# Folding the edge and node cells at the end of a sharded graph step, with the branch of the second path ahead of the last rows

**Profile.** The page is one execution under the profiler, slowest core; times in us unless marked ns, Lnnn a source line. Parts: engine busy times, 40 slices in busy tenths (PEclk is TensorE's granted clock), DMA queues, the critical chain, the costliest instruction groups (busy, mean ns, idle before and its releaser), DMA issues. The chain is left out here.

```text
span 865.5 us, 7180 instructions; the slowest of 8 cores (858.6 to 865.5 us)
## 1 busy us (share of the span) xinstructions
PE 670.1 (77%) x2812; PEld 238.1 (28%) x2812; DVE 93.7 (11%) x496; ACT 158.9 (18%) x227; POOL 185.1 (21%) x129
## 2 busy tenths in 40 slices
PE   3667667777676676786888887898888999979994
PEld 1112122222222121121222222332322333236742
DVE  0001002002001020020020100200200501011123
ACT  2000212112121212121121111121320244513211
POOL 3000212112121212121121211121320544514212
PEclk9888999999999999999999999899998999999976
DMA  8999999999999999999999999999999999999400
GB/s 279 340 340 322 343 341 330 340 340 338 341 338 340 341 344 335 333 340 340 329 340 337 340 341 338 302 336 352 336 336 343 304 334 346 340 341 298 181 0 16
DMA packets 39288, 271.72 MB, mean 314 GB/s; under 512 B 5648, under 2 KB 5968, under 8 KB 6480
## 3 DMA queue, kind: packets, MB, share of 16 engines
q1 hardware_dynamic: 39248, 271.20, 92.9%
HBM read 270.92 MB, written 0.26 MB: 313 GB/s over the span
## 5 line engine op out<-in xcount | busy, mean ns | idle before, releaser
L446 PE MATMUL ps<-ring,xh 128*64 128x512 f32 (+2 forms) x2048 | 493.6, 573 | 162.4 <-DMA ring<-in_rows 162.3
L446 PEld LDWEIGHTS ps<-ring,xh 128*64 128x64 f32 x2048 | 150.1, 142 | 480.0 <-DMA ring<-in_rows 265.4
L403 POOL TENSOR_TENSOR cnt<-cnt,sgn 128x1024 f32<-128x1024 f32 x64 | 151.4, 2366 | 512.7 <-ACT sgn L327 426.7
L327 ACT ACTIVATE sgn<-slab 128x1024 fp32r<-128x1024 f32 x64 | 67.6, 1057 | 400.9 <-issue 343.7
L577 DVE SCALAR_TENSOR_TENSOR y<-ps,xh 128x64 f32<-128x64 f32 x64 | 10.6, 221 | 665.4 <-PE ps L456 665.3
L512 PE MATMUL ps<-slab,xh 128*128 128x512 f32 x160 | 76.3, 600 | 0.0
L330 ACT ACTIVATE junk<-sgn 128x1024 bf16<-128x1024 f32 x64 | 67.7, 1057 | 2.0
L480 PE MATMUL ps<-slab,xh 128*64 128x512 f32 x96 | 52.8, 680 | 4.4 <-DMA slab<-in_slab 4.4
L338 ACT COPY sums_t<-ps 128x512 f32<-128x512 f32 (+2 forms) x16 | 8.5, 532 | 250.1 <-PE ps L446 250.1
L498 PE MATMUL ps<-sgn,parts 128*128 128x512 f32 x112 | 41.1, 448 | 15.5 <-DVE parts L608 15.5
L503 PE MATMUL ps<-slab,xh 128*64 128x512 f32 x96 | 49.0, 633 | 0.0
(11 more groups left out here) (101 smaller groups left out, 159.5 us busy)
## 6 DMA issues: line engine op xcount, KB each, us to landing
ring<-in_rows SPq DMA_DIRECT2D x224, 1024.0 KB, 15.8
slab<-in_slab SPq DMA_DIRECT2D x32, 1024.0 KB, 18.6
slab<-in_x SPq DMA_DIRECT2D x4, 512.0 KB, 16.2
out<-slab SPq DMA_DIRECT2D x2, 128.0 KB, 2.0
wie<-in_wie SPq DMA_DIRECT2D x1, 192.0 KB, 15.9
whh<-in_whh SPq DMA_DIRECT2D x1, 96.0 KB, 15.6
wihn<-in_wihn SPq DMA_DIRECT2D x1, 48.0 KB, 15.6
wT<-in_wT SPq DMA_DIRECT2D x1, 32.0 KB, 16.4
```

What stands on the lines that cost most here:

```text
L327: nc.scalar.activation(sgn[:, i % 2, :], slab[:, tile % SLAB, :], ACT.Sign).then_inc(s["sign_ready"], 1)
L403: nc.gpsimd.tensor_tensor(out=cnt[:, :], in0=cnt[:, :], in1=sgn[:, i % 2, :].bitcast(F32), op=ALU.add).then_inc(s["counted"], 1)
L446: ins = mm(acc(block_n)[HI if half else LO, :], xh[:, what, 0:D], ring[:, n % RING, at:at + width], start=first == (n, i), stop=end == (n, ...
```

**Starting point.**

| what | value |
|---|---|
| median of 3 runs | 868.78 us (863.74 to 871.55) |
| the profiled execution | 867.32 us; span 865.5 us |
| spans of the 8 cores | 858.6 to 865.5 us |
| TensorE matmul busy | 670.1 us (77%) |
| VectorE, ScalarE, GpSimd busy | 93.7, 158.9, 185.1 us |
| strips and slab loaded | 270.92 MB read from HBM |

**Task.**

```python
def step(x, adj):                                  # x 8192 x 64, adj 8192 x 8192
    outer = 0.01 * sum(x * (adj @ x), axis=1)
    h = layernorm(x + 1 - 0.1 * x - outer)         # x + first layer
    A = adj - diag(adj)
    plus, minus = (A > 0) @ h, (A < 0) @ h
    edge = gru_cell(concat(plus, minus), h, w_ih_e, w_hh_e, b_ih_e, b_hh_e)
    hw = h @ W
    att = softmax(where(A > 0, leaky(concat(plus @ W, minus @ W) @ a), NEG), axis=1)
    node = gru_cell((att * A) @ hw, h, w_ih_n, w_hh_n, b_ih_n, b_hh_n)
    d = diag(adj)
    return layernorm(h + d * edge + d * node)
# gru_cell: r, z = sigmoid(...); n = tanh(inn + r * hn); (1 - z) * n + z * h
```

**Modification.**

- `Quick` takes the place of `Post` on the first path. Columns 0 to 511 of a cell lie in partitions 0 to 63 and columns 512 to 1023 in 64 to 127, for the edge cell and the node cell each; the node cell's last steps are cut in two parts of 256 columns.
- The own part of the candidate gate (`hnf`), the rows' base and the scaled identities are made in the stream, at strips 184 to 190.
- The counts, the flag and two own-state gate products stand ahead of the last strip on TensorE. Flag and branch lie in the same block as the stream: VectorE, ScalarE, GpSimd and SyncE branch when the flag is made, TensorE behind the last strip and the turned last rows.
- The last tile is normalised by `normalise_last`, with no split of `h`; its sign product is an F32 product in partitions 0 to 63, beside the direct one in 64 to 127.
- Tiles that become ready before the end of block 13 follow each other at every second strip; before, those ready from strip 194 on followed at every strip.

```diff
-                follows(tile, 2 if ready[tile] < self.ends[11] + 3 else 1)
+                follows(tile, 2 if ready[tile] < self.ends[13] else 1)
...
+            if n == STRIPS - 1:
+                pe.wait_ge(s["xt_kept"], 1)
+                pe.wait_ge(s["factors_made"], 3)
+                pe.wait_ge(s["weighed"], plan.after(BLOCKS - 2))
+                pe.wait_ge(s["misses"], 1)
+                mm(missed, b["flag_f"][:, :], b["ones"][:, 0:1], start=True, stop=True).then_inc(s["misses"], 1)
+                post.count_products(pe)
+                pe.wait_ge(s["acc_copied"], BLOCKS - 1)
+                post.own_part(post.RE, 0, 0)
+                pe.wait_ge(s["flag_made"], 1)
+                post.own_part(post.ZE, 1, 0)
...
-        post.own_part(R(0), 0, 0)
-        turn_rows(BLOCKS - 1)
-        post.own_part(Z(0), 1, 0)
-        pe.wait_ge(s["ht_kept"], CHUNKS)
-        post.count_products(pe, counts)
-        pe.wait_ge(s["weighed"], plan.after(BLOCKS - 1))
-        post.own_part(R(1), 0, 1)
-        sign_products(plan.h_order[-1])
-        for c in range(CHUNKS):
-            h_chunk(plan.h_order[-1], c)
-        pe.wait_ge(post.s["counts_read"], 1)
-        post.own_part(Z(1), 1, 1)
-        post.tensor(pe)
-
-        pe.wait_ge(s["misses"], 1)
-        mm(missed, b["flag_f"][:, :], b["ones"][:, 0:1], start=True, stop=True).then_inc(s["misses"], 1)
+        pe.wait_ge(s["last_weighed"], 1)
+        mm(ps[:, SPARE_BANK, D:2 * D], sums_t[:, 0:P], b["minus_r"][:, :], start=True, stop=True).then_inc(s["last_turned"], 1)
+        with pe.If(some_negative(pe)):
+            stream_over(pe)
+            full.tensor(pe)
+        with pe.Else():
+            last_products(plan.h_order[-1])
+            post.tensor(pe)
...
+        def last_products(tile):
+
+            i = plan.h_index[tile]
+            slab_loaded(pe, tile)
+            pe.wait_ge(s["sign_ready"], 2 * i + 1)
+            pe.wait_ge(s["h_made"], plan.after(BLOCKS - 1))
+            for c in range(CHUNKS):
+                mm(ps[LO, S_BANK + c, :], xh[:, tile, D:], sgn[:, i % 2, BANK * c:BANK * c + BANK].bitcast(F32),
+                   start=False, stop=True, skip_group_check=True).then_inc(post.s["s_last"], 1)
+                mm(ps[HI, XT_BANK + c, :], xh[:, tile, D:], slab_cols(tile, c), start=False, stop=True,
+                   skip_group_check=True).then_inc(post.s["t_last"], 1)
...
+        def normalise_last():
...
+            nc.vector.tensor_tensor(out=sums_t[:, 0:P], in0=acc(n), in1=b["xt"][:, :], op=ALU.mult).then_inc(s["last_weighed"], 1)
+            dve.wait_ge(s["last_turned"], 1)
+            c.after(nc.vector.tensor_tensor(out=y[:, 0, :], in0=ps[:, SPARE_BANK, D:2 * D], in1=b["base_last"][:, :], op=ALU.add))
+            c.after(nc.vector.bn_stats(stats[:, 0, 0:6], y[:, 0, :]))
+            nc.vector.bn_aggr(stats[:, 0, 6:8], stats[:, 0, 0:6]).then_inc(s["averaged"], 1)
...
+        with dve.Else():
+            post.counts(dve)
+            normalise_last()
+            post.vector(dve)
...
+class Quick:
...
+    def own_part(self, bank, gate, cell, at=slice(0, BANK)):
+
+        for half in (LO, HI):
+            self.nc.tensor.matmul(self.b["ps"][half, bank, at], self.b["whh"][half, gate, D * cell:D * cell + D],
+                                  self.b["htf"][half, at], start=True, stop=False, skip_group_check=True)
...
+        edge(self.RE, 0, "edge_r")
+        edge(self.NE, 2, "edge_n", first=True)
+        for sub in range(self.SUBS):
+            self.own_part(self.RN[sub], 0, 1, self.part(sub))
...
+        edge(self.ZE, 1, "edge_z")
+        for sub in range(self.SUBS):
+            pe.wait_ge(s["scaled"], sub + 1)
+            node(self.RN[sub], 0, self.part(sub), "node_r")
+            node(self.NN[sub], 2, self.part(sub), "node_n", first=True)
+            if sub == 0:
+                pe.wait_ge(s["reset_e"], 1)
+                self.own_part(self.ZN, 1, 1)
+        node(self.ZN, 1, slice(0, BANK), "node_z")
...
+        for sub in range(self.SUBS):
+            pe.wait_ge(s["state_n"], sub + 1)
+            turn_back(self.nn[:, 1, :], sub, "ident_minus_half", end=True).then_inc(s["turned_back"], 1)
```

More of the change, by code:

```diff
@@ L241, in build_gnn @@
             wie=keep("wie", [P, 2, 3, D]),
-            whh=keep("whh", [D, 3, P]),
+            whh=keep("whh", [P, 3, P]),
+            biasf=keep("biasf", [P, 2, 2, 3]),
+            brzf=keep("brzf", [P, 2, 2]),
+            bhnf=keep("bhnf", [P, 2]),
+            base_last=keep("base_last", [P, D]),
+            minus_r=keep("minus_r", [P, D]),
             wihn=keep("wihn", [D, 3, D]),
@@ L255, in build_gnn @@
         )
+        b["hnf"] = b["slab"][:, 16, :].rearrange("p (c n) -> p c n", c=2)
+        b["xt"] = b["slab"][:, 19, 0:P]
+        b["htf"], b["ident_half"], b["ident_minus_half"] = b["ax"][:, 0:BANK], b["ax"][:, 4 * P:5 * P], b["ax"][:, 5 * P:6 * P]
         s = {n: sem(n) for n in (
@@ L259, in build_gnn @@
             "weighed outer_made based halves_summed averaged shifted rstd h_made h_high h_low "
-            "sign_ready counted s_done h_done x_done own_sums_kept diagonal_out ht_turned ht_kept "
+            "sign_ready counted s_done h_done x_done own_sums_kept diagonal_out ht_turned ht_kept hn_turned hn_kept "
+            "xt_turned xt_kept last_weighed last_turned last_chain factors_made "
             "misses flag_made").split()}
@@ L264, in build_gnn, with stream @@
         s["slab"] = [sem(f"slab_loaded{i}") for i in range(SLOTS)]
-        fast = Post(nc, a, b, s, sem, "f_", 1)
+        fast = Quick(nc, a, b, s, sem)
         full = Full(nc, a, b, s, sem)
         with nc.Block() as block:
[L268 to L273, removed]
+            stream(nc, block, a, b, s, fast, full)
+def stream(nc, block, a, b, s, post, full):
     plan = Plan()
@@ L279, in stream @@
     outer, y, stats, rs = b["outer"], b["y"], b["stats"], b["rs"]
-    counts = ps[:, SPARE_BANK:SPARE_BANK + 1, :]
-    missed = ps[0:1, R(0), 0:1]
+    missed = ps[0:1, ROWS_BANK, 0:1]
     def slab_loaded(eng, tile):
@@ L289, in acc, with some_negative, stream_over @@
         return ps[:, n % 2, 0:P * WIDTHS[n]]
+    def some_negative(eng):
+        eng.wait_ge(s["flag_made"], 1)
+        return eng.value_load(b["flag"][0:1, 0:1], min_val=0, max_val=1) > 0
+    def stream_over(eng):
+        eng.wait_ge(s["x_done"], TILES - EARLY)
+        eng.wait_ge(s["s_done"], TILES - 1)
+        eng.wait_ge(s["h_done"], TILES - 1)
+        eng.wait_ge(s["counted"], TILES)
+        eng.wait_ge(s["sign_ready"], 2 * TILES)
+        eng.wait_ge(s["h_made"], TILES)
+        eng.wait_ge(s["xt_kept"], 1)
+        eng.wait_ge(post.s["base_ready"], 2)
     @block.sync
@@ L310, in _ @@
             if n == weights_at - 8:
-                for name in ("wT", "a12", "wie", "whh", "wihn", "bias", "dnat"):
+                for name in ("wT", "a12", "wie", "whh", "wihn", "bias", "biasf", "dnat"):
                     sp.dma_start(b[name][:], a[name]).then_inc(s["weights_loaded"], 16)
-        post.sync(sp)
+        with sp.If(some_negative(sp)):
+            stream_over(sp)
+            full.sync(sp)
+        with sp.Else():
+            post.sync(sp)
     @block.scalar
@@ L340, in _ @@
         for n in range(STRIPS):
-            if n in plan.ends:
+            if n in plan.ends[:-1]:
                 keep_sums(plan.ends.index(n))
@@ L348, in _ @@
             if n == plan.ht_at:
-                for k in range(CHUNKS):
-                    act.wait_ge(s["ht_turned"], k + 1)
-                    nc.scalar.copy(ax[:, BANK * k:BANK * k + BANK], ps[:, SPARE_BANK, :]).then_inc(s["ht_kept"], 1)
+                act.wait_ge(s["ht_turned"], 1)
+                nc.scalar.copy(b["htf"][:, :], ps[:, SPARE_BANK, :]).then_inc(s["ht_kept"], 1)
+                act.wait_ge(s["biases_made"], 4)
+            for cell in range(2):
+                if n == plan.ht_at + 2 * cell + 2:
+                    act.wait_ge(s["hn_turned"], 2 * cell + 2)
+                    nc.scalar.activation(b["hnf"][:, cell, :], ps[:, SPARE_BANK, :], ACT.Identity,
+                                         bias=b["bhnf"][:, cell:cell + 1], scale=0.5).then_inc(s["hn_kept"], 1)
+            if n == plan.ht_at + 6:
+                act.wait_ge(s["xt_turned"], 2)
+                nc.scalar.copy(b["xt"][:, :], ps[:, SPARE_BANK, 0:P]).then_inc(s["xt_kept"], 1)
             for tile in plan.at(plan.sign_at, n):
@@ L359, in _ @@
                 nc.scalar.copy(b["va"][:, 1, 1:2], made[:, 0:1]).then_inc(s["weights_kept"], 1)
-                nc.scalar.copy(b["w2"][HI, :, :], made[HI, D:4 * D].rearrange("p (t d) -> p t d", d=D)
+                nc.scalar.copy(b["w2"][:, :, :], made[:, D:4 * D].rearrange("p (t d) -> p t d", d=D)
                                ).then_inc(s["weights_kept"], 1)
-        post.copy_sums(act, nc.scalar.copy, 0)
-        post.scalar(act)
+        with act.If(some_negative(act)):
+            stream_over(act)
+            full.scalar(act)
```

(104 more changed lines are left out.)

232 lines of the change are left out of this document (231 added, 1 removed).

**After the run.** New time over old: 0.9861, so faster.

The changed kernel takes 856.62 us (median of 10 runs, 855.0 to 860.48) against 869.27 us (10 runs) of the kernel before: ratio 0.9861, 95% interval 0.9835 to 0.9887. On the chip of the last experiments the same kernel measured 858.0 against 867.94 us, ratio 0.9884 (0.9866 to 0.9902). It is faster by 1.2 to 1.4%, 10 to 12.7 us.

A forecast was written before the change was run, and what follows sets the result against it. DMA was taken to pace the row stream, followed by a 48.8 us serial tail. Its parts, 11.1 to 10, 30.5 to 21 and 7.2 to 3 us, make 34 us, 14.8 less: 854 us, range 847 to 861.

The forecast's parts named there:

- The cells: Tail behind the last tile's products: cells, normalisation and flag fall from 30.5 to 21 us through the folded layout.
- The clock: Risk in the tail: a granted clock of 0.66, as behind 820 us, may take as much as 1 us.
- The last tile: First tail part, until the last tile's products are through: 11.1 to 10 us, including 3 us delay and 1 us branch.
- The end behind the result: Last tail part, behind the flag: 7.2 us of block end, second branch and exit become 3 us, only the store.
- The strongest way to the other side: Tail: two jumps wait for code, up to 7.2 us each, moved products add 3: 871 us; chance of over 1% slower 0.02.
- The late tiles: Row stream before the tail: spacing late tiles at every second strip may give back 1 us.

**Why the prediction was right on the time, and where a step missed.**

The time was forecast at 854 us, 14.8 us less; it is 856.62 us, 12.7 us less (9.9 us less on a second chip). The main cause of the gain is that TensorE's work in the last serial stage shrank: from the logits to the result it is busy for 24 to 25 us before and 14.1 to 14.5 us on seven of eight cores after, and the stage falls from 29.0 to 21.1 us (mean of eight cores). The rest is the end behind the result, 7.7 to 2.6 us. No other stage became shorter. With the branch put back into its second block the tail was still 8.9 us shorter than before, and the kernel 7.5 us faster; with the early branch alone, nothing folded, it was 1.1 us slower. Part of the 8 us came through a higher clock that the sum had not counted on, which is luck, as told below.

- **The cells, forecast at 30.5 to 21 us: right in size.** Counted as the sum counts it, from the end of the last tile's products to the flag, the mean before is 30.7 us; after, to the result, it is 21.1 us, and 20.5 to 20.8 us on seven cores. Two of the reasons were not. First, I let the fold halve the own-state products (the products with `h` itself). Before, one such product did both cells for 512 columns, in 1.05 us; folded, one does both halves for one cell, in 0.93 us. What shrank that group is that the candidate's part went into the stream (1.9 us when put back) and that a repeated gate product is gone. The fold paid where a product filled 64 columns only. From logits to result, at a like mean clock of 0.78 (core 5 before, core 2 after; busy us, mean ns):

```profile
L794 PE MATMUL ps<-slab,wie 128*64 128x512 f32 x12 | 7.7, 776 | 0.0
L799 PE MATMUL ps<-slab,w 64*64 64x512 f32 x12 | 5.8, 602 | 0.0
L784 PE MATMUL ps<-ax,whh 64*128 64x512 f32 x7 | 5.2, 847 | 0.0
```

```profile
L871 PE MATMUL ps<-slab,wie 128*64 128x512 f32 x12 | 4.7, 913 | 0.0
L876 PE MATMUL ps<-slab,w 64*64 64x256 f32 x16 | 2.1, 382 | 0.0
...
L876 PE MATMUL ps<-slab,w 64*64 64x512 f32 x4 | 1.0, 589 | 0.0
```

  The edge products (L794, L871) fall from 7.7 to 4.7 us, and to 3.0 us on core 5 at the full clock; the node products (L799, L876) from 5.8 to 3.1 us. Second, I expected VectorE to become the limit. It is busy for 13.09 of 20.56 us on core 5, but the chain there still runs through TensorE:

```profile
824.74 1.88 PE ps L890 x16
826.61 1.87 PE ps L871 x8
828.48 1.01 PE ps L854 x8
829.49 1.02 PE ps L902 x16
830.52 0.86 PE ps L871 x4
831.37 1.01 PE ps L876 x8
832.38 0.86 PE ps L854 x4
833.24 0.48 PE ps L876 x4
...
835.79 3.41 PE ps L882 x28
839.25 0.06 issue
839.30 0.86 DVE slab L1009 x4
```

  These nine pieces are 12.4 of the 20.56 us. The Trainium skill, TensorEngine Tiling (Array Packing), in "Key Properties", says that tiles operate independently and can load and multiply in parallel. The trace agrees: eight edge records, four into partitions 0 to 63 and four into 64 to 127, take 1.87 us at the full clock, where two such records one behind the other took 1.00 us in the kernel before (core 1):

```profile
842.33 1.00 PE ps L794 x2
```

- **The clock was in the sum without my saying so.** Of the 8 us, some 3.7 come on the seven cores where the granted clock is 0.91 or more in this stage; before, it is 0.76 to 0.79 there on every core. A core of the changed kernel that had 0.78 took 24.28 us, 4.5 less than a core before at the same mean clock, and 3 more than the 21 us forecast. That the stage came out at 21 us is thus in part luck. The forecast had put the clock at one microsecond of risk. The higher clock goes with the folded cells: with the early branch alone and nothing folded it was 0.77 to 0.80 on all cores, and folded with no early branch it was 0.91 or more on six of eight.

- **The last tile, forecast at 11.1 to 10 us with everything in it: this is the step that failed.** From a common mark (the split of the next-to-last block's `h`), the logits start 0.9 us later than before; I had 1.1 us of gain. Counted as the sum counts it, to the end of the last tile's products, the loss is about 2 us (16.0 to 18.0), for the own-state product of 1.1 us that stood between these products and the logits is gone. Two terms were too small. The flag, the counts and two gate products ahead of the last strip cost 3.9 us on the slowest core, not "some 3"; and the branch, priced at 1 us, leaves 2.1 us open between `h` and the first product. With the second path and its branch left out it is 0.15 us, and the logits start 2.7 us earlier. TensorE does nothing for 4.4 us on that core, from the turned rows (823.84) to the first product (828.22), and only 2.1 us of this pass behind the making of `h`. The side-by-side products of the last tile take 3.5 us on average, where they took 4.5 one behind the other. The Trainium skill, Runtime: NRT & Kernel Launch, in "Instruction fetch mechanics", says that a taken branch to a target outside the current pages has to wait for a DMA fetch. The traces agree as far as they go: with the early branch in the unfolded kernel, TensorE has 3.73 us without work or a named wait behind it. In the changed kernel, too, the wait goes with the loading of code: on each of the eight cores exactly one packet of the DMA queue q8, kind instruction, falls between the turned rows and the first product (core 2, 823.8 to 828.3 us: packets, MB, share):

```profile
q8 instruction: 1, 0.02, 1.9%
```

  With the branch taken from there (put back into a second block, or left out with the second path) no core has one in the 4.4 us behind the turned rows, and the gap is 2.2 us. In the kernel with the candidate's own products put back behind the logits, one core has two such packets, and its gap is 5.5 us where the other seven have one packet and 3.9 to 4.4 us. How the time divides between the load and the rest of the sequencer's work, the traces do not tell.

- **The end behind the result, forecast at 7.2 to 3 us: right.** It is 2.6 us. Counted from the last result, and not from the flag as in the forecast, it was 7.7 us before.

- **The strongest way to the other side, that two jumps on the chain and the moved products eat the gain (871 us): right that the jump waits for code, but not in size.** One jump is on the chain, TensorE's, and 2.1 us of it show; the sum of this case had two at up to 7.2 us. In the kernel before, the early branch alone delays the last tile's first product by 6.5 us and so uses up the 5.3 us that it wins at the end. In the changed kernel the counts and the gate products lie ahead of the branch, and the loss is 2 us against the 5.1 won.

- **The late tiles, 1 us: not shown.** With the old spacing of the late tiles the kernel measured 0.989 of the time before, against 0.9861 and 0.9884 with the new one on other chips. Ahead of the tail the old spacing took 0.2 to 0.8 us more than two other folded kernels on its chip (an estimate from mean spans less tails), which is inside the scatter. Moreover, that part is about 1 us longer in the changed kernel than in the one before (the mean span fell by 10.9 us, the tail by 11.5 to 12.1). The 297 GB/s stretch belonged to one core; the others had 326 to 340 GB/s there with the same spacing.

What stays open: which part of the 4.5 us at a like mean clock is the edge cell's, the node cell's or the turning back's, as no run undid the fold, as a whole or cell by cell (TensorE's busy time by groups above is not time on the chain); and why the clock falls where it does.

**What to carry to other kernels.**

In a serial tail, look at how many of TensorE's columns and partitions a product fills before looking at vector work: two half-width products side by side cost what one costs. Branch early only where the engine on the critical path has nothing to do while it branches; moving the same branch without moving the work that filled its wait gained nothing. And compare tails core by core from a common mark: the slowest core's span mixes the tail with when its stream ended, and with the clock that it happened to get.

**What the runs showed of the hardware that was not expected.**

- Where TensorE branches over the long skipped path it does nothing for 3.7 us (unfolded) to 4.4 us (changed), with no record of a wait; 2.2 us of the latter pass in the kernel with no branch too, while `h` is made.
- The granted clock fell in such a gap: on core 2 of the changed kernel TensorE is idle from 823.84 to 828.22, the mean granted clock is 0.75 from 824 to 828 and 0.50 from 828 to 832, the lower level (1.2 GHz); eight edge records took 3.61 us there and 1.87 us on core 5 at the full 2.4 GHz. One core of eight in one trace, and two of eight in the other, stayed so for much of the cells' stage. The kernel without a branch also had two such cores (0.78), so the branch's gap alone doesn't decide it.
- The own product 128 columns wide took 1.05 us and the pair of 64-column ones 0.93 us: a fold gains little where the columns were already full.
